# Clock-keeping matrix products removed around the border of phases 1 and 2, and one pair of pieces of phase 1 exchanged on TensorE

## What was changed

Of `WARM` the entries from `("PV", 15, 3)` to `("PV", 16, 1)` go: 108 products in 18 places ahead of pieces of batch 15 of phase 1 and of the first batches of phase 2. The 142 products of the other entries stay. In the table of phase 1 the ninth start time of `S` goes from 5.695 to 5.685. The transposed scores `T` of unit 5 of the last group have 78.691, which less the period of 73.001 is 5.690. So in batches 1 to 15 the piece `S` (unit 8 of the first group) of a batch is now issued ahead of the piece `T` (last group, unit 5) of the batch before it, not behind it. Only TensorE's order changes.

```diff
@@ -158,7 +158,7 @@
             "tc a0": [-52.252],
             "qk": [-44.764, -42.828, -39.525, -35.928],
             "tm v0": [9.49],
-            "S": [-5.932, -4.951, -1.695, -0.778, 0.761, 1.402, 3.201, 5.33, 5.695, 7.35, 8.427, 12.458, 15.717,
+            "S": [-5.932, -4.951, -1.695, -0.778, 0.761, 1.402, 3.201, 5.33, 5.685, 7.35, 8.427, 12.458, 15.717,
                 16.832, 17.66, 19.987, 20.352, 27.552, 32.648, 33.067, 36.318, 39.915, 40.571, 42.36, 42.78, 45.928,
@@ -365,10 +365,7 @@
 WARM = {
-    ("qk", 0, 0, 0): 4, ("S", 0, 0, 0): 36, ("PV", 15, 3): 5, ("tm", "p0", 15): 5, ("tc", "x0", 15): 10,
-    ("xq", 15, 0): 5, ("xs", 15, 0): 4, ("xp", 15, 0): 12, ("xp", 15, 2): 4, ("xp", 15, 3): 9, ("xp", 15, 6): 12,
-    ("xp", 15, 7): 3, ("tm", "xw", 15): 4, ("up", 0, 0, 0): 4, ("gg", 0): 9, ("up", 1, 0, 0): 3, ("S", 16, 0, 0): 5,
-    ("S", 16, 2, 0): 5, ("PV", 16, 1): 9, ("S", 30, 2, 9): 4, ("T", 31, 0, 0): 4, ("S", 31, 1, 0): 6,
+    ("qk", 0, 0, 0): 4, ("S", 0, 0, 0): 36, ("S", 30, 2, 9): 4, ("T", 31, 0, 0): 4, ("S", 31, 1, 0): 6,
     ("N", 31, 1): 3, ("S", 31, 2, 9): 4, ("N", 31, 2): 3, ("PV", 31, 3): 7, ("tc", "p1", 15): 3, ("tm", "p1", 15): 4,
```

## The computation

```python
x = _layernorm(x + attn0(x))            # 16 heads of 16, causal, Fourier bias
x = _layernorm(x + xattn0(ctx, x))      # 64 context keys, 16 heads
x = _layernorm(x + ffn0(x))             # 2 shared and 8 routed experts, top 2
x = _layernorm(x + attn1(x))            # causal, low-rank projections
x = _layernorm(x + xattn1(x, ctx))      # one head, masked
x = _layernorm(x + ffn1(x))             # 256 -> 1024 -> 256
```

## The kernel as it stood

| what | before |
|---|---|
| median of 3 runs | 3583.49 us (3575.9 to 3583.93) |
| profiled execution's own time | 3577.31 us |
| its span | 3575.6 us |
| its mean granted TensorE clock | 0.972 |
| PE busy | 3319.9 us (93%) |
| DVE busy | 2632.6 us (74%) |
| ACT busy | 2291.3 us (64%) |
| POOL busy | 1052.5 us (29%) |

### One profiled run, no edit

How to read it: one execution, slowest core, us unless ns; L and a number is a source line. 1 busy time by engine, 2 the same in 40 slices (tenths; PEclk the granted TensorE clock), 3 DMA queues, 4 the chain that set the end, 5 groups by cost and what they waited for, 6 DMA issues and landing times. The chain is left out here.

```text
span 3575.6 us, 59525 instructions
## 1 busy us (share of the span) xinstructions
PE 3319.9 (93%) x20506; PEld 2496.8 (70%) x20506; DVE 2632.6 (74%) x7173; ACT 2291.3 (64%) x4066; POOL 1052.5 (29%) x1589
## 2 busy tenths in 40 slices
PE   4999999999999898999999999999999875999998
PEld 4677777777777676777777777777777555666664
DVE  5688888888888665677777777777777534788886
ACT  4677777777777643565666665656666543688886
POOL 2244434444444343222222222222222210111110
PEclk8999999999999899999999999999999977999999
DMA  7644545545455222444444444454445411011010
GB/s 196 102 87 95 87 79 102 103 85 88 85 98 94 53 77 53 91 84 83 88 87 86 90 91 88 92 94 91 92 90 90 74 37 71 12 36 36 24 36 24
DMA packets 203403, 283.41 MB, mean 79 GB/s; under 512 B 48928, under 2 KB 132256, under 8 KB 194272
## 3 DMA queue, kind: packets, MB, share of 16 engines
q1 hardware_dynamic: 203104, 279.59, 39.4%
HBM read 179.62 MB, written 96.73 MB: 77 GB/s over the span
## 5 line engine op out<-in xcount | busy, mean ns | idle before, releaser
L2271 ACT ACTIVATE pt<-ps 128x512 f32<-128x512 f32 x1280 | 730.7, 597 | 292.5 <-PE ps L1536 285.6
L1923 DVE CUSTOM_DVE_ANT_0 ps<-ps,future 128x512 f32<-128x512 f32 (+3 forms) x1024 | 482.4, 515 | 158.0 <-PE ps L1511 155.7
L2475 POOL TENSOR_SCALAR_AFFINE_SELECT pt<-pt 128x256 f32<-128x256 f32 x1024 | 382.3, 409 | 702.6 <-ACT pt L2271 702.6
L1511 PE MATMUL ps<-k_stack,q_stack 96*128 96x512 f32 (+3 forms) x1536 | 412.0, 340 | 55.7 <-DVE nmax L1916 22.2
L1916 DVE TENSOR_REDUCE nmax<-ps 128x1 f32<-128x512 f32 (+2 forms) x768 | 355.9, 502 | 114.2 <-PE ps L1517 113.3
L1536 PE MATMUL ps<-q_stack,k_stack 100*128 100x512 f32 (+3 forms) x1536 | 403.9, 345 | 18.9 <-ACT q_stack L2254 12.7
L2481 POOL TENSOR_TENSOR rs<-rs 128x4 f32<-128x4 f32 x96 | 97.3, 1013 | 862.2 <-DVE rs L1959 862.2
L1511 PEld LDWEIGHTS ps<-k_stack,q_stack 96*128 96x128 f32 x1536 | 261.9, 192 | 106.1 <-DVE nmax L1916 27.6
L1536 PEld LDWEIGHTS ps<-q_stack,k_stack 100*128 100x128 f32 x1536 | 258.1, 193 | 85.4 <-ACT pt L2271 24.6
L1550 PE MATMUL ps<-pt,v_ones 128*32 128x512 f32 (+3 forms) x4096 | 309.0, 443 | 3.4 <-POOL pt L2475 3.0
L1365 PE MATMUL ps<-eh,w_hi 128*128 128x512 f32 x640 | 267.7, 418 | 13.7 <-DVE el L1894 4.1
(11 more groups left out here) (298 smaller groups left out, 8324.4 us busy)
## 6 DMA issues: line engine op xcount, KB each, us to landing
qk_scratch<-parts SPq DMA_DIRECT2D x64, 1024.0 KB, 4.5
q_stack<-qk_scratch SPq DMA_DIRECT2D x288, 128.0 KB, 5.0
k_stack<-qk_scratch SPq DMA_DIRECT2D x288, 128.0 KB, 5.7
gate_of<-gate_scratch SPq DMA_DIRECT2D x128, 256.0 KB, 5.7
x_mid<-x_ring SPq DMA_DIRECT2D x32, 512.0 KB, 2.8
x_ring<-x_mid SPq DMA_DIRECT2D x32, 512.0 KB, 5.0
q_stack1b<-qk_scratch SPq DMA_DIRECT2D x96, 128.0 KB, 5.0
k_stack1b<-qk_scratch SPq DMA_DIRECT2D x96, 128.0 KB, 5.6
```

The lines of the kernel that those rows point to most:

```text
L1511: done = e.matmul(bank(bank_of[piece])[:, at:at + width], q[0:96, base + h, t * P:(t + 1) * P], k[0:96, base + h, 0:width], start=a.layer ...
L1923: done = e.tensor_tensor_reduce(src, src, future[:, SEQ - width:SEQ], -1.0, 3e38, ALU.add, ALU.min, nmax[:, g % 2, to:to + 1])
L2271: e.activation(dst, src, ACT.Exp).then_inc(exp_up.sem)
L2475: done = e.affine_select(out=blk, in_=blk, compare_op=ALU.is_ge, fill=0.0, base=0, pattern=[[0, 2], [1, P]], channel_multiplier=-1)
```

## Expected

The prediction took TensorE to bound the kernel where the change acts. 24 us of products less 11 of waits and 4 of clock, with 0 for the exchange, saved 9 us: from 3583.5 to about 3575 us, range 3561 to 3591 us.

## Measured

Run time stayed within half a per cent, down by 0.42%.

| what | before | after |
|---|---|---|
| median | 3582.43 us (5 runs, 3575.9 to 3583.93) | 3566.68 us (5 runs, 3560.34 to 3570.43) |
| profiled span | 3575.6 us | 3561.5 us |
| mean granted clock | 0.972 | 0.972 |

The ratio is 0.9958, with a 95% interval from 0.9946 to 0.9969: the kernel became 11 to 19 us faster, 15.75 us by the medians and 14.1 us by the profiled spans.

A forecast was written before the change was run, and what follows sets the result against it.

The forecast's parts named there:

- this side: Whole kernel: faster by over 0.3%, chance 0.38, against 0.46 for within 0.3% and 0.16 for slower by over 0.3%.
- TensorE bounds the border: Where the change acts, from 1325 to 1350 us, TensorE is busy 24.43 of 25 us, VectorE 19.08, ScalarE 9.66.
- 24 us of TensorE's time leave: In a stretch where TensorE hardly stops, removing 108 products, 216 instructions at 0.112 us each, frees 24 us.
- 11 us turn into waits: At the removed products' places, about 11 of the 24 us become waits for next pieces that aren't ready.
- The example for such a wait: Twelve products at 1334.29 us stand ahead of transposes of softmax results, which depend on GpSimd and VectorE; they take 2.68 us.
- 4 us for the clock: New, shorter gaps cost one clock drop at half its roughly 6 us or a little more: 4 us.
- The drop that this term was scaled from: Ahead of 1200 us, 7.14 us idle was followed by 25 us at clock 0.74: about 6 us of work missing.
- The exchanged pair costs nothing: Pieces at 708.97 and 709.29 us follow without idle time in a full TensorE; a 0.3 us shift is absorbed: 0.
- Kept to the end: Behind the stretch, TensorE stays fullest and engines walk a fixed order, so the saving should mostly last to the end.

## Review

### Why the prediction was right

The main cause of the gain: the 108 products held TensorE for 0.223 us each at full clock in a stretch where it was the fullest engine, so taking them out gave back most of that time. With the products out and nothing else changed the kernel took 3565.64 us against 3580.89 us, a ratio of 0.9962 (0.9949 to 0.9975), against 0.9958 for the whole change. The whole change made the kernel 0.42% faster; the prediction had given this side a chance of 0.38 and a change within 0.3% the larger one, 0.46.

- **TensorE bounds the border: right.** In the changed kernel it is still busy for 247.28 of 287.5 us there, more than any other engine, and every place with a ready piece behind it returned nearly the products' own time.
- **24 us of TensorE's time leave: right.** The traces give 25.4 us, since nine of the products had run mostly at half clock, 3.3 us for what takes 2.0 at full clock. A float32 product of 128 columns took 0.223 us. The Trainium skill, FP8 and Floating Point Precision, section TensorE Precision Notes, says that true FP32 takes four passes through the array. With the isolated gap at N = 128 of the Trainium skill, TensorE: Matmul & The Clock Gate, section Back-to-back issue gap (about 56 ns), four passes come to an estimated 0.224 us. The trace agrees, with 0.223 us.
- **11 us turn into waits: somewhat too large.** At the places themselves 6.0 us did (25.4 of own time, 19.4 of steps), and some 5.6 us more were given back further on, in later waits and in stretches at half clock that now fell on real work. The sum of waits and clock had been put at 15 us and measured 11.6. Of the 11.6, 1.4 us belong to a dip that both kernels have and about 1 us to the other dips, which leaves an estimated 9 us for waits.
- **The example for such a wait was the wrong one.** The prediction said that the twelve products ahead of the transposes at 1336.97 us stood ahead of pieces not yet ready. They were ready: removing these twelve gained 2.6 of 2.7 us. The wait lay at a later pair of transposes, where twelve products had filled 2.16 us of waiting for GpSimd and removing them gained 0.35 us. Both places look alike in a trace of the kernel before, as the products hide the idle time; only a trace without them shows which is which. With 31 products put back at six places with such waits the kernel's ratio to before was 0.9966, and with 31 at three places without waits 0.9984; against 0.9962 with none that is 1.4 and 7.9 us. The 1.4 us can't be told from nothing.
- **4 us for the clock: this is the term that was mis-sized.** It measured about 1 us, in one pair of traces. The mean granted clock of the border is 0.92 before and after, with 47.8 us at 1.2 GHz in both. New dips of 3.4 us each near 1312 and 1363 us of the changed kernel cost 1.3 and 1.5 us. The kernel before had 6.8 us more at 1.2 GHz near 1390 and 1459 us, and their absence gave 1.7 us back. The Trainium skill, TensorE: Matmul & The Clock Gate, section Terms, prices time at the lower rate as its length times one less the rate's share; by that rule 47.8 us would cost an estimated 23.9 us in either kernel, and the difference is nothing. The traces agree that the time at 1.2 GHz is equal; what it costs depends on the work that it falls on, and that made the 1 us.
- **The drop that this term was scaled from was read too simply.** The prediction took the clock of 0.74 between 1200 and 1225 us as what one idle time of 7.14 us costs. By the trace's record there are two dips. The first runs from 1192.4 to 1202.7 us, and most of it lies ahead of 1200 us. The second, from 1212.9 to 1223.1 us, makes up most of the 0.74, and what stood just ahead of it were idle times of 0.46, 1.17 and 0.84 us. So gaps shorter than 7.14 us were followed by a dip as long. That the term came out small is due to the dips missing later on, which the prediction didn't foresee; in this it had luck.
- **The exchanged pair costs nothing: right, but the two rows named for it, at 708.97 and 709.29 us, were a look-alike pair** of other units, 21 us ahead of the exchanged one. The exchange alone measured a ratio of 0.9999 (0.9984 to 1.0014) and drifted by 0.4 us over fourteen batches.
- **Kept to the end: right, with a loss of a tenth.** Of the 15.5 us by which the changed kernel was ahead at 1508 us, 14.0 were left at 2778 us and 14.1 at the end.

The forecast of 3575 us, from 24 us of products less 11 of waits and 4 of clock, was 8.3 us above the 3566.68 us measured. Of this 3.4 us are waits and clock (15 forecast, 11.6 measured), 1.4 us the products' own time (24 and 25.4, with those at half clock), 1.6 us a lower median of the kernel before in its five runs (3582.43 us) and the rounding of the sum, and the other 1.9 us the difference between 15.75 us by the medians and the 13.8 us that the traces account for.

### What to carry to other kernels

Filler work on the engine that bounds a stretch costs its own time wherever the next piece is ready, and little where it is not; the first amount at a place fills the wait, and the next costs in full (here 0.35 us for the first twelve products and 2.7 us for the next twelve). A trace of the kernel with the filler can't tell the two apart, but one run without it can, by the step in the start of the same instruction behind each place. Whether such work keeps the clock is to be shown by the granted clock of the same stretch without it; here the mean was 0.92 with and without. Single dips say more than the mean: two stretches stayed at 2.4 GHz in all four traces with the products that filled the waits there, and fell to 1.2 GHz for 3.4 us each in all three without. The 31 products at such places cost too little to be told from nothing.

### What the runs showed of the hardware that was not expected

Some of the clock dips are tied to places and some are not. The dips of 3.4 us near 1312 and 1363 us of the changed kernel came in all three traces without the products that had filled the waits there, and in none of the four with them. Kernels with the same products at the border differed all the same: 47.8 and 41.0 us at half clock with all 108, and 47.8 and 41.0 us with none. The larger scatter is elsewhere, at the end of phase 2: with the products out alone the mean granted clock from 2775 to 3070 us was 0.77, against 0.81 before. The gain in that trace, 12.3 us at 2765 us, was 6.3 us at 2887 us:

```profile
2765.37 0.32 PE L1522 MATMUL ps<-ident,nmax 128*100 128x128 f32 x1
...
2886.70 0.32 PE L1522 MATMUL ps<-ident,nmax 128*100 128x128 f32 x1 [0.36 <-DVE nmax L1920]
```

Before, these stand at 2777.67 and

```profile
2893.00 0.32 PE L1525 MATMUL ps<-ident,nmax 128*100 128x128 f32 x1 [0.36 <-DVE nmax L1923]
```

That profiled execution took 3571.25 us, while the median of the five of the same kernel was 3565.64 us. A difference of 6 us in one profiled pair can thus come from a stretch that neither kernel changed, and the place of a gain has to be read from the starts of the same instructions along the trace.
